# Eight-core attention chain: stacked split rows laid out by dimension, ones and pads written at the start, group matrix loaded first

## The chip, the cores and the metric

The kernel runs on all 8 cores of one Trainium2 chip. Each core works on 2 of the 16 images with its own copy of the parameters and exchanges nothing with the others. The metric is the device time of the slowest core, in microseconds; an execution was also recorded by the hardware profiler. TensorE's clock has two levels, 1.2 and 2.4 GHz; the profile gives what was granted as a share of the full one.

## What is computed

Four attention blocks follow each other on images of 128 channels and 32 x 32 = 1024 positions:

```
L0: x = x + Wo attn(q, k, v) + bo,        q, k, v from silu(group_norm(x)), 1 head of 128
L1: x = x*sigmoid(fc2 relu(fc1 mean(x))) + x;  o = attn(x), 4 heads of 32;  x = o*sigmoid(gate o) + o
L2: x = x + Wo attn(x) + bo,              8 heads of 16
L3: x = x + Wproj attn(group_norm(x)) + b, 8 heads of 16
attn: softmax(q k^T * scale) v over all 1024 positions, in float32
```

## The kernel before

A core has two slots, one for each image, and goes through 8 turns: turn t is slot t % 2 in layer t // 2. Turns 0 and 1 are layer 0, 2 and 3 layer 1, 4 and 5 layer 2, 6 and 7 layer 3. While the attention of one turn runs, the entry of the next turn (`enter`: norm or gate, projections, splitting, stacking) is woven into it by `Alongside`, which hands out its steps over the points of the attention loop. Every engine has its own program with the same points, written out by hand; order on an engine is program order, and semaphores tie the engines together. The first entry, of turn 0, stands alone ahead of the loop.

In layers 1 to 3, q and k are split into three bf16 parts each (`q_h`, `q_m`, `q_l`, `k_h`, `k_m`, `k_l`) by ScalarE, VectorE and GpSimd. The scores are then one bf16 contraction over stacked rows: six products of parts (`TERMS`, line 53), for layers 2 and 3 with 16 rows each in one stack of 96 (`SPLIT`), for layer 1 with 32 rows each in two stacks of 96. SP builds the stacks by DMA inside SBUF (`stack`, lines 795 to 802): channels are ordered by dimension and then head, so that a part, 128 rows of 1024 bf16, becomes d partitions of several heads. The row block of term i starts at partition `d * i`. A part is copied once for every term that it is in: 3 times h, twice m, once l, for q and for k, so 12 DMAs of 256 KB in each of turns 2 to 7. `rows` (804 to 824) waits for each part in turn before it issues its copies. All of them count up `rows_landed`; TensorE waits for the whole at the start of a layer 1 turn (`start`, 700 to 707), and in layers 2 and 3 ahead of `max_of_first_unit` (561), which runs matmuls of line 490 for the row maxima. VectorE reduces those (1345), the negated maxima are turned, split and brought by SP (`shift`, 826 to 832, tile `max_rows`) into two further rows of `q_rows` (96 and 97, `SPLIT:SHIFT`). The matching two rows of `k_rows` are ones, and the score matmuls of layers 2 and 3 (601) contract over 98 rows.

The ones in `k_rows`, zeros in `v_pad` and a column of ones in `v_pad` are written by GpSimd in `setup` (1014 to 1022), after its part of turn 0 is issued, with a wait behind each; ScalarE waits for all six at turn 2 (1166). In that time VectorE works on turn 0's attention (scaling of probabilities, 1457) and turn 1's entry (silu, 1403 and 1408).

At the start SP issues five loads: image 0, the columns (biases and scales), the weights of layer 0 with the group matrix `groups` as their first 128 columns, image 1, the other weights. TensorE waits for the first weights (771) before all else. The norm of turn 0 is: statistics on VectorE (1242, 1245), a matmul with `groups` for the group mean (442), warm-up matmuls on `groups` and `q0` (434), a second one for the variance, a power on GpSimd (932), then scale and bias on VectorE.

Of the kernel before, what the change touches and what calls it, by code (L numbers as in the profile page):

```python
# [36 lines left out]
BATCH, C, HW = 16, 128, 32  # L37
B = BATCH // CORES
N = HW * HW
SLOTS = B  # L40
# [12 lines left out]
TERMS = [("h", "h"), ("h", "m"), ("m", "h"), ("m", "m"), ("h", "l"), ("l", "h")]  # L53

SPLIT = len(TERMS) * DIM[2]
SHIFT = SPLIT + 2
# [65 lines left out]
def idle(n):  # L122

    for _ in range(n):
        yield
# [75 lines left out]
def slot_layer(turn):  # L201

    return turn % SLOTS, turn // SLOTS
# [32 lines left out]
def build(nc, x, p, out):  # L236

    with ExitStack() as ctx:
# [17 lines left out]
        k_rows = pair("k_rows", [128, 8, N], BF16)  # L256
        v_full = pair("v_full", [128, CH, C])
        v_pad = pair("v_pad", [128, CH, 8, 32])
# [35 lines left out]
        at, w = 0, {}  # L294
        for n, width in WEIGHTS.items():
# [41 lines left out]
            xn_ready=1, scaled=1, q_high=1, q_rest=1, q_middle=1, q_low=1, k_high=1, k_rest=1, k_middle=1, k_low=1,  # L337
            rows_landed=16, den_landed=16, inv_ready=1, inv_landed=16, pooled_ready=1, gain_ready=1, vec_did=1,
            x0=16, x1=16, stored=16, columns_in=16, first_in=16, rest_in=16, derived_ready=1, power_ready=1, pads_ready=1,
            spread_full=1, spread_taken=1, unit_scaled=1,  # L340
        )
        S = {n: sem(n) for n in EVENTS}
# [30 lines left out]
        def _(pe):  # L373
# [57 lines left out]
            def warm_up(count):  # L431

                for _ in range(count):
                    pe.matmul(mix_ps[:, 0:C], w["groups"], w["q0"], start=True, stop=True)

            def norm(turn):

# [80 lines left out]
            def enter(turn):  # L518
                s, layer = slot_layer(turn)
                if layer == 0:  # L520
                    yield from norm(turn)
                    yield from idle(SILU_STEPS)
                    yield from project(turn, 0, xn)
                if layer == 1:
                    yield from idle(MIX_STEPS)

                    pe.wait_ge(S["mix_out"], t["mix_out"].value(mixes[0]))
                    yield from out_project(turn, s, [w["o0"]], 0)
                    yield from idle(FC1_AT)

                    pe.wait_ge(S["pooled_ready"], t["pooled_ready"].next())
                    beside = use_beside(turn, "fc1")
                    pe.matmul(beside[0:32, 0:1], w["fc1"], pooled[:, :], start=True, stop=True).then_inc(S["beside_full"], 1)
                    yield from idle(FC2_AT - FC1_AT)
                    beside = use_beside(turn, "fc2")
                    pe.wait_ge(S["beside_taken"], taken.value(USE[turn, "fc1"]))
                    pe.matmul(beside[:, 0:1], w["fc2"][0:32, :], hidden[:, :], start=True, stop=True).then_inc(S["beside_full"], 1)
                    yield from idle(EXCITE_STEPS - FC2_AT)
                    yield from project(turn, 1, xn)
                    t["rows_landed"].n += 2 * len(TERMS)  # L540
                    yield from idle(SPLIT_STEPS - V_STEPS + LAND_STEPS[1])
                if layer == 2:

                    pe.wait_ge(S["mix_out"], t["mix_out"].value(mixes[0]))
                    for i, half in enumerate(HALVES):
                        beside = use_beside(turn, f"gate{i}")
                        pe.matmul(beside[:, :], w["gate"], y[s][:, half], start=True, stop=True).then_inc(S["beside_full"], 1)
                        yield from idle(2)
                    yield from idle(GATE_STEPS - 4)
                    yield from project(turn, 2, xs[s])  # L550
                    t["rows_landed"].n += 2 * len(TERMS)
                    yield from idle(SPLIT_STEPS - V_STEPS + LAND_STEPS[2])
                if layer == 3:
                    yield from finish_mix(turn, s, 2)
                    yield from norm(turn)
                    yield from project(turn, 3, xn)
                    t["rows_landed"].n += 2 * len(TERMS)
                    yield from idle(SPLIT_STEPS - V_STEPS + LAND_STEPS[3])
                if layer >= 2:

                    pe.wait_ge(S["rows_landed"], t["rows_landed"].so_far())
                    yield from max_of_first_unit(s, layer)
# [137 lines left out]
            def start(turn, first):  # L700


                s, layer = slot_layer(turn)
                pe.wait_ge(S["beside_taken"], taken.value(USE[turn, "v1"]))
                if layer == 1:
                    pe.wait_ge(S["rows_landed"], t["rows_landed"].so_far())
                scores(s, layer, 0, slot_layer(turn - 1)[1], first=first)

            def attention(turn, entry):
# [58 lines left out]
                entry.end()  # L768


            pe.wait_ge(S["first_in"], 16)
            Alongside(enter(0), ENTER_STEPS[0], 1).end()
            start(0, 0)
            whole_pass(attention, enter, finish, setup)
# [8 lines left out]
        def _(sp):  # L783
# [3 lines left out]
            first = list(WEIGHTS).index("o0")  # L787
            split = sum(list(WEIGHTS.values())[:first])
            sp.dma_start(x_in[0][:, :], x[0, :, :]).then_inc(S["x0"], 16)
            sp.dma_start(columns[:, :], p["columns"]).then_inc(S["columns_in"], 16)  # L790
            sp.dma_start(weights[:, 0:split], p["weights"][:, 0:split]).then_inc(S["first_in"], 16)
            sp.dma_start(x_in[1][:, :], x[1, :, :]).then_inc(S["x1"], 16)
            sp.dma_start(weights[:, split:], p["weights"][:, split:]).then_inc(S["rest_in"], 16)

            def stack(s, layer, rows, name, part):

                heads, d = HEADS[layer], DIM[layer]
                for i, term in enumerate(TERMS):
                    if term[name == "k"] == part:
                        r, h = (d * (i % 3), heads * (i // 3)) if layer == 1 else (d * i, 0)  # L800
                        source = (qp if name == "q" else kp)[part]
                        sp.dma_start(rows[s][r:r + d, h:h + heads, :], source[:, :]).then_inc(S["rows_landed"], 16)

            def rows(s, layer):

# [115 lines left out]
        def _(pool):  # L921
# [89 lines left out]
                entry.end()  # L1011
                tile_0[0] += STEPS[layer]

            def setup():


                pads = [(tile, value) for s in range(SLOTS)
                        for tile, value in ((v_pad[s][:, :, :, :], 0.0), (k_rows[s][SPLIT:SHIFT, :, :], 1.0),
                                            (v_pad[s][:, :, :, 16:17], 1.0))]
                for i, (tile, value) in enumerate(pads):  # L1020
                    pool.memset(tile, value).then_inc(S["pads_ready"], 1)
                    pool.wait_ge(S["pads_ready"], i + 1)

            Alongside(enter(0), ENTER_STEPS[0], 1).end()
            whole_pass(attention, enter, finish, setup)

        @block.scalar
        def _(act):  # L1030
# [131 lines left out]
            def attention(turn, entry):  # L1162
                s, layer = slot_layer(turn)
                if turn == SLOTS:

                    act.wait_ge(S["pads_ready"], 3 * SLOTS)
                steps = STEPS[layer] // UNITS[layer]
                for i in range(STEPS[layer]):
                    n = tile_0[0] + i
# [30 lines left out]
                entry.end()  # L1200


            act.wait_ge(S["columns_in"], 16)
            act.activation(squash[:, :], b["q0"], ACT.Tanh)
            Alongside(enter(0), ENTER_STEPS[0], 1).end()
# [357 lines left out]
```

## Time and profile before

| | us |
|---|---|
| median of 2 runs | 775.7 (775.28 to 776.12) |
| the profiled execution's own time | 776.68 |
| its span on the slowest core (7) | 774.8 |
| spans of the 8 cores | 766.9 to 774.8 |
| TensorE matmul busy | 664.4 (86%) |
| VectorE busy | 523.3 (68%) |
| ScalarE busy | 431.4 (56%) |
| GpSimd busy | 99.5 (13%) |
| mean granted clock, slowest core | 0.926 |

The busy shares are means over four layers with different limits. A matmul counts as busy while it is in the pipeline, so that 86% is not 86% of what TensorE could do; and at half the clock the same matmul is busy for longer. The rows below are of core 7. A landing is the time from the issue of a DMA to its last byte. "issue" in a chain or a wait is time in which the profile shows nothing that the engine waited for.

### The profile page before, as it was taken

To read this page: it belongs to the slowest core of one execution; us is meant where nothing else is said; L and a number is where in the kernel's file an instruction comes from. 1 tells how busy PE (TensorE), PEld (TensorE's weight loads), DVE (VectorE), ACT (ScalarE), POOL (GpSimd) and SP (SyncE) were. 2 spreads that over 40 slices of the span, in tenths; PEclk is the share of its full clock that TensorE was granted. 3 is DMA by queue.
4 is the path that set the end of the run, shared out by engine and by line. 5 is a ranking of instruction groups with operands and counts; after the bars stand their busy time and mean duration, and the time that the engine had idled before them with its cause. 6 is when DMAs were issued, how large, how long until landed. Compare 5 with 4: busy or idle time off the path is not lost.

```text
span 774.8 us, 8654 instructions; the slowest of 8 cores (766.9 to 774.8 us)
## 1 busy us (share of the span) xinstructions
PE 664.4 (86%) x3230; PEld 228.9 (30%) x3230; DVE 523.3 (68%) x917; ACT 431.4 (56%) x552; POOL 99.5 (13%) x91
## 2 busy tenths in 40 slices
PE   5669985998893887899799999679999949999997
PEld 4235443332230221243232233123233212323222
DVE  2772352468573788579598877659886928898661
ACT  3334263477684232577466757437657717667583
POOL 0450031005041000013000202100011300001000
PEclk9959998899997668999899999979999969999998
DMA  4000039009449000019200002910000940000000
GB/s 137 1 0 0 1 50 113 1 1 113 50 54 111 1 0 1 0 24 117 24 1 2 6 1 31 118 18 1 4 2 1 116 48 1 3 4 1 1 28 27
DMA packets 13497, 23.50 MB, mean 30 GB/s; under 512 B 3088, under 2 KB 3216, under 8 KB 13328
## 3 DMA queue, kind: packets, MB, share of 16 engines
q1 hardware_dynamic: 13456, 22.96, 22.7%
q8 instruction: 25, 0.41, 0.2%
q14 instruction: 16, 0.13, 0.1%
HBM read 2.65 MB, written 1.05 MB: 5 GB/s over the span
## 4 chain that ended last, share of the span: by engine, by line
PE 63%; DVE 13%; DMA 10%; issue 7%; ACT 4%; POOL 3%; SPq 0%; ACTq 0%; DVEq 0%; POOLq 0%
PE mix_ps L658 13%; PE side_ps L490 13%; PE score_ps L601 11%; DMA k_rows<-k_l 8%; DVE row_max L1345 6%; PE score_ps L593 4%; PE mix_ps L629 4%; PE side_ps L419 3%; DVE probs L1478 2%; PE score_ps L587 2%; PE side_ps L426 2%; PE side_ps L466 2%; PE mix_ps L647 2%; DMA q_rows<-max_rows 1%; ACT probs L1180 1%
## 5 line engine op out<-in xcount | busy, mean ns | idle before, releaser
L1345 DVE TENSOR_REDUCE row_max<-side_ps 128x1 f32<-128x512 f32 x512 | 324.5, 683 | 110.9 <-PE side_ps L490 109.9
L1186 ACT ACTIVATE probs<-score_ps 128x1024 f32<-128x1024 f32 x256 | 250.6, 1023 | 140.0 <-PE score_ps L601 139.9
L490 PE MATMUL side_ps<-k_rows,q_rows 96*128 96x512 bf16 x512 | 201.6, 397 | 49.8 <-DMA k_rows<-k_l 36.9
L601 PE MATMUL score_ps<-q_rows,k_rows 98*128 98x512 bf16 x512 | 174.9, 386 | 6.6 <-DMA q_rows<-max_rows 4.7
L1180 ACT ACTIVATE probs<-probs,row_shift 128x1024 f32<-128x1024 f32 x80 | 91.7, 1147 | 109.3 <-DVE probs L1478 109.3
L658 PE MATMUL mix_ps<-probs,v_pad 128*32 128x512 f32 x1024 | 139.0, 615 | 0.6 <-ACT probs L1186 0.6
L1478 DVE TENSOR_SCALAR_CACHE_REDUCE probs<-score_ps 128x1024 f32<-128x1024 f32 x80 | 97.0, 1219 | 49.9 <-PE score_ps L593 38.0
L490 PEld LDWEIGHTS side_ps<-k_rows,q_rows 96*128 96x128 bf16 x512 | 49.9, 98 | 214.3 <-DVE row_max L1345 111.8
L593 PE MATMUL score_ps<-k_rows,q_rows 96*128 96x512 bf16 x256 | 74.6, 414 | 11.2 <-issue 7.7
L601 PEld LDWEIGHTS score_ps<-q_rows,k_rows 98*128 98x128 bf16 x512 | 49.8, 99 | 69.7 <-issue 19.1
L960 POOL TENSOR_TENSOR y<-y,xn 128x512 f32<-128x512 f32 x12 | 15.2, 1268 | 256.1 <-ACT xn L1084 256.1
L593 PEld LDWEIGHTS score_ps<-k_rows,q_rows 96*128 96x128 bf16 x256 | 23.3, 103 | 64.3 <-issue 40.9
L658 PEld LDWEIGHTS mix_ps<-probs,v_pad 128*32 128x32 f32 x1024 | 20.3, 108 | 53.8 <-issue 44.5
L587 PE MATMUL score_ps<-k,q 128*128 128x512 f32 x64 | 34.2, 661 | 0.8 <-ACT v_full L1053 0.7
L619 PE MATMUL side_ps<-weights_sb,probs 128*128 128x128 f32 x128 | 19.4, 294 | 13.6 <-DVE probs L1457 11.2
L629 PE MATMUL mix_ps<-probs,v_full 128*128 128x512 f32 x64 | 30.7, 616 | 0.0
L1000 POOL TENSOR_TENSOR v_scaled<-v_full,row_inv 128x128 f32<-128x128 f32 x16 | 6.8, 426 | 162.5 <-DVE row_inv L1462 162.5
L647 PE MATMUL mix_ps<-probs,v_scaled 128*32 128x512 f32 x128 | 21.4, 748 | 4.2 <-POOL v_scaled L1000 4.2
L419 PE MATMUL side_ps<-xn,weights_sb 128*128 128x512 f32 x40 | 22.8, 651 | 2.5 <-ACT q L1041 1.1
L941 POOL TENSOR_TENSOR q<-q,q_h 128x512 f32<-128x512 f32 x6 | 7.0, 1159 | 127.8 <-ACT q_h L1066 127.8
L619 PEld LDWEIGHTS side_ps<-weights_sb,probs 128*128 128x128 f32 x128 | 16.2, 152 | 23.4 <-DVE probs L1457 14.5
L1153 ACT ACTIVATE y<-mix_ps 128x512 f32<-128x512 f32 x20 | 12.0, 599 | 19.0 <-PE mix_ps L629 10.7
(130 smaller groups left out, 477.5 us busy)
## 6 DMA issues: line engine op xcount, KB each, us to landing
q_rows<-q_h SPq DMA_DIRECT2D x18, 256.0 KB, 6.3
k_rows<-k_h SPq DMA_DIRECT2D x18, 256.0 KB, 9.5
q_rows<-q_m SPq DMA_DIRECT2D x12, 256.0 KB, 13.2
k_rows<-k_m SPq DMA_DIRECT2D x12, 256.0 KB, 15.9
q_rows<-q_l SPq DMA_DIRECT2D x6, 256.0 KB, 13.4
k_rows<-k_l SPq DMA_DIRECT2D x6, 256.0 KB, 17.2
weights_sb<-weights SPq DMA_DIRECT2D x1, 1232.0 KB, 11.0
x_in<-x SPq DMA_DIRECT2D x2, 512.0 KB, 5.8
```

What stands on the lines that cost most here:

```text
L419: pe.matmul(beside_at[turn, f"{name}{i}"][:, :], w[f"{name}{layer}"], src[:, half], start=True, stop=True).then_inc(S["beside_full"], 1)
L490: pe.matmul(tile[:, :], q_rows[s][0:SPLIT, h, chunk(c)], k_rows[s][0:SPLIT, h, keys], start=True, stop=True).then_inc(S["max_tile"], 1)
L587: ins = pe.matmul(tile[:, HALVES[j]], q[s][:, chunk(i)], k[s][:, HALVES[j]], start=True, stop=True)
L593: ins = pe.matmul(tile[:, keys], q_rows[s][0:L1_ROWS, a, chunk(c)], k_rows[s][0:L1_ROWS, a, keys], start=a == h, stop=a != h)
L601: ins = pe.matmul(tile[:, HALVES[j]], k_rows[s][0:SHIFT, h, chunk(c)], q_rows[s][0:SHIFT, h, HALVES[u % 2]], start=True, stop=True)
L629: ins = pe.matmul(mix_ps[:, :], v_full[s][:, c, :], probs[:, 4 * u:4 * u + 4, chunk(c)], start=c == 0, stop=c == CH - 1)
L647: ins = pe.matmul([mix_ps, side[0]][j][cols, :], v_scaled[:, c % 2, cols], probs[:, (first + h) % RING, HALVES[j]], start=c == 0, stop=c = ...
L658: ins = pe.matmul(mix_ps[32 * h:32 * h + 32, :], v_pad[s][:, c, 4 * (u // 2) + h, :], probs[:, (n - 1 + h // 2) % RING, HALVES[h % 2]], st ...
L1180: act.activation(probs[:, n % RING, :], probs[:, n % RING, :], ACT.Exp, bias=row_shift[:, i % RING:i % RING + 1], scale=-1.0, accum_out=ro ...
L1186: act.activation(probs[:, n % RING, :], score_ps[n % 2][:, :], ACT.Exp, scale=SCALE[layer]).then_inc(S["probs_ready"], 1)
L1345: vec.tensor_reduce(row_max[s][:, i:i + 1], tile[:, :], AX.X, ALU.max).then_inc(S["max_taken"], 1)
L1478: vec.tensor_scalar(probs[:, n % RING, :], score_ps[n % 2][:, :], -SCALE[0] if layer == 0 else -1.0, None, ALU.mult, ALU.min, accum_out=ro ...
```

## The change

The stacked rows go by dimension and then term: row `d * 6 + i` (layers 2 and 3) or `d * 3 + i % 3` (layer 1) instead of `16 * i + d` or `32 * (i % 3) + d`. The source, the count and the bytes of the DMAs stay. GpSimd writes zeros, column of ones and one row of ones at the very start, and SP copies that row of ones to the others of both slots by two DMAs. The columns and the group matrix are loaded by ScalarE's queue, the rest of the first weights by SP; TensorE waits for the group matrix first, and for the other weights before the first projection. The warm-up matmuls use `groups` on both sides.

```diff
             def warm_up(count):
...
-                    pe.matmul(mix_ps[:, 0:C], w["groups"], w["q0"], start=True, stop=True)
+                    pe.matmul(mix_ps[:, 0:C], w["groups"], w["groups"], start=True, stop=True)
@@ TensorE, enter
                     yield from idle(SILU_STEPS)
+                    if turn == 0:
+                        pe.wait_ge(S["first_in"], 16)
                     yield from project(turn, 0, xn)
@@ TensorE, start
                     pe.wait_ge(S["rows_landed"], t["rows_landed"].so_far())
+                if turn == 2 * SLOTS:
+                    pe.wait_ge(S["ones_landed"], 2 * 16)
@@ TensorE, before turn 0
-            pe.wait_ge(S["first_in"], 16)
+            pe.wait_ge(S["groups_in"], 16)
@@ SP
             sp.dma_start(x_in[0][:, :], x[0, :, :]).then_inc(S["x0"], 16)
-            sp.dma_start(columns[:, :], p["columns"]).then_inc(S["columns_in"], 16)
-            sp.dma_start(weights[:, 0:split], p["weights"][:, 0:split]).then_inc(S["first_in"], 16)
+            sp.dma_start(weights[:, C:split], p["weights"][:, C:split]).then_inc(S["first_in"], 16)
             sp.dma_start(x_in[1][:, :], x[1, :, :]).then_inc(S["x1"], 16)
             sp.dma_start(weights[:, split:], p["weights"][:, split:]).then_inc(S["rest_in"], 16)
+            sp.wait_ge(S["ones_ready"], 1)
+            one = k_rows[0][SPLIT:SHIFT, 0:1, :]
+            sp.dma_start(k_rows[0][SPLIT:SHIFT, 1:8, :], one.broadcast_to([2, 7, N])).then_inc(S["ones_landed"], 16)
+            sp.dma_start(k_rows[1][SPLIT:SHIFT, :, :], one.broadcast_to([2, 8, N])).then_inc(S["ones_landed"], 16)
@@ SP, stack
-                        r, h = (d * (i % 3), heads * (i // 3)) if layer == 1 else (d * i, 0)
+                        r, step, h = (i % 3, 3, heads * (i // 3)) if layer == 1 else (i, len(TERMS), 0)
                         source = (qp if name == "q" else kp)[part]
-                        sp.dma_start(rows[s][r:r + d, h:h + heads, :], source[:, :]).then_inc(S["rows_landed"], 16)
+                        sp.dma_start(rows[s][r:d * step:step, h:h + heads, :], source[:, :]).then_inc(S["rows_landed"], 16)
@@ GpSimd
-            def setup():
-                pads = [(tile, value) for s in range(SLOTS)
-                        for tile, value in ((v_pad[s][:, :, :, :], 0.0), (k_rows[s][SPLIT:SHIFT, :, :], 1.0),
-                                            (v_pad[s][:, :, :, 16:17], 1.0))]
-                for i, (tile, value) in enumerate(pads):
-                    pool.memset(tile, value).then_inc(S["pads_ready"], 1)
-                    pool.wait_ge(S["pads_ready"], i + 1)
+            def pads():
+                pool.memset(k_rows[0][SPLIT:SHIFT, 0:1, :], 1.0).then_inc(S["ones_ready"], 1)
+                pool.wait_ge(S["ones_ready"], 1)
+                for s in range(SLOTS):
+                    pool.memset(v_pad[s][:, :, :, :], 0.0).then_inc(S["pads_ready"], 1)
+                    pool.wait_ge(S["pads_ready"], 2 * s + 1)
+                    pool.memset(v_pad[s][:, :, :, 16:17], 1.0).then_inc(S["pads_ready"], 1)
+                    pool.wait_ge(S["pads_ready"], 2 * s + 2)
+            pads()
             Alongside(enter(0), ENTER_STEPS[0], 1).end()
-            whole_pass(attention, enter, finish, setup)
+            whole_pass(attention, enter, finish)
@@ ScalarE
-                    act.wait_ge(S["pads_ready"], 3 * SLOTS)
+                    act.wait_ge(S["pads_ready"], 2 * SLOTS)
@@ ScalarE, at the start
+            act.dma_start(columns[:, :], p["columns"]).then_inc(S["columns_in"], 16)
+            act.dma_start(w["groups"], p["weights"][:, 0:C]).then_inc(S["groups_in"], 16)
             act.wait_ge(S["columns_in"], 16)
```

## Rows read from the trace of the kernel before

**Rows 1.** The page's part 4: the chain that ended last.
```profile
PE 63%; DVE 13%; DMA 10%; issue 7%; ACT 4%; POOL 3%; SPq 0%; ACTq 0%; DVEq 0%; POOLq 0%
PE mix_ps L658 13%; PE side_ps L490 13%; PE score_ps L601 11%; DMA k_rows<-k_l 8%; DVE row_max L1345 6%; PE score_ps L593 4%; PE mix_ps L629 4%; PE side_ps L419 3%; DVE probs L1478 2%; PE score_ps L587 2%; PE side_ps L426 2%; PE side_ps L466 2%; PE mix_ps L647 2%; DMA q_rows<-max_rows 1%; ACT probs L1180 1%
```

**Rows 2.** Waits, whole span: total us, times, longest us.
```profile
PE side_ps L490 <- DMA k_rows<-k_l: 36.9, 3, 12.7
...
PE score_ps L593 <- issue: 7.7, 1, 7.7
...
PE score_ps L601 <- DMA q_rows<-max_rows: 4.7, 1, 4.7
```

**Rows 3.** Timeline 30 to 52 us, GpSimd and VectorE: start, duration, instruction.
```profile
30.51 1.80 POOL L1021 MEMSET v_pad<- 128x2048 f32 x1
...
32.38 6.92 POOL L1021 MEMSET k_rows<- 2x8192 bf16 x1
...
32.58 7.26 DVE L1457 TENSOR_SCALAR probs<-probs,row_inv 128x1024 f32<-128x1024 f32 x1
...
39.77 0.53 DVE L1403 TENSOR_SCALAR xn<-x_in,norm_scale,norm_bias 128x512 f32<-128x512 f32 x1
...
42.09 7.22 DVE L1403 TENSOR_SCALAR xn<-x_in,norm_scale,norm_bias 128x512 f32<-128x512 f32 x1
...
50.14 0.75 DVE L1457 TENSOR_SCALAR probs<-probs,row_inv 128x1024 f32<-128x1024 f32 x1
```

**Rows 4.** Chain in order of time, 20 to 110 us: start us, us, what.
```profile
54.03 2.04 PE side_ps L419 x2
56.08 3.41 PE score_ps L587 x4
...
76.61 1.72 PE score_ps L587 x4
...
100.74 1.05 PE side_ps L419 x2
```

**Rows 5.** Timeline from the start to 12 us, all engines.
```profile
4.86 0.34 DVE L1220 TENSOR_SCALAR worked_out<-columns_sb 128x1 f32<-128x1 f32 x4 [4.86 <-DMA columns_sb<-columns]
...
5.29 1.29 DVE L1242 BATCH_NORM_STATS2 stats<-x_in 128x6 f32<-128x512 f32 x2
6.61 0.21 DVE L1245 BATCH_NORM_AGGREGATE mv<-stats 128x2 f32<-128x12 f32 x1
...
8.21 0.59 PE L442 MATMUL side_ps<-mv,weights_sb 128*128 128x1 f32 x2 [8.21 <-DMA weights_sb<-weights]
```

**Rows 6.** Windows: busy us (x) by engine, then granted clock, DMA share, GB/s.
```profile
112.00:132.00 20.00, 14.32 (x60) 7.99 (x57) 9.38 (x14) 9.25 (x12) 7.43 (x6) 0.98 1.09 127
228.00:248.00 20.00, 11.16 (x61) 2.79 (x60) 11.21 (x22) 12.57 (x22) 6.73 (x8) 0.90 1.08 117
252.00:256.00 4.00, 2.59 (x6) 0.84 (x7) 1.38 (x2) 0.00 (x0) 0.00 (x0) 0.50 0.00 0
346.00:347.00 1.00, 1.00 (x6) 0.35 (x4) 0.80 (x2) 1.00 (x2) 1.00 (x1) 1.00 1.03 223
```

**Rows 7.** Chain again, 230 to 631 us.
```profile
233.96 18.62 DMA k_rows<-k_l
...
364.00 9.80 DMA q_rows<-max_rows
...
381.51 1.00 PE mix_ps L658 x8
...
609.70 21.00 DMA k_rows<-k_l
632.20 1.87 PE mix_ps L658 x8
```

**Rows 8.** Instructions of tile k_rows, its last line.
```profile
DMA to landing us min/median/max: 5.0/12.5/21.0
```

**Rows 9.** DMA view, 736 to 746 us: two stores of 256 KB.
```profile
GB/s 0 0 0 0 0 0 0 0 0 0 0 0 0 0 29 111 377 385 385 385 377 82 0 0 0 0 0 0 0 0 0 0 0 0 0 0 0 0 0 0
```

More of the change, by code:

```diff
@@ L339, in build @@
             x0=16, x1=16, stored=16, columns_in=16, first_in=16, rest_in=16, derived_ready=1, power_ready=1, pads_ready=1,
+            ones_ready=1, ones_landed=16, groups_in=16,
             spread_full=1, spread_taken=1, unit_scaled=1,
```

## The prediction

> **What bounds the kernel now.** I read the chain that ended last first. TensorE holds 63% of it, and DMA holds 10%, nearly all of it one tile, `k_rows<-k_l`, with 8% [rows 1]. So the kernel is bound by TensorE with holes in it, and the question is which holes this change touches. The waits view gives the holes of TensorE: three waits for `k_rows<-k_l` with 36.9 us together (turns 4, 6 and 7, some 12.3 us each), one of 7.7 us before line 593, which is the start of turn 2 (layer 1) and stands as "issue" though it is the wait for `rows_landed`, and one of 4.7 us for the shift DMA `q_rows<-max_rows` in turn 5, which queues behind the stacking DMAs [rows 2]. Together 49.3 us.
>
> The timeline near 30 to 50 us shows a second kind of hole. GpSimd writes ones into two partitions of `k_rows`, 8192 elements each, in 6.92 us; a VectorE scaling that begins 0.2 us later takes 7.26 us, where its like takes 0.75 us, and the second such fill (the same length, at 42.10) meets a TENSOR_SCALAR of 7.22 us that takes 0.53 us elsewhere [rows 3]. Both VectorE instructions lie on the chain.
>
> **The fills.** Removed from the busy stretch: two fills of 2 x 8192 and four of `v_pad`. The two VectorE instructions fall back to their plain length: 7.26 - 0.75 = 6.5 and 7.22 - 0.53 = 6.7, together 13.2 us. Nothing else is late in their place: scores and exponentials of the next tile waited for just these two. There is a second part. After the holes TensorE runs at the lower of its two levels, 1.2 GHz: two projections take 2.04 us instead of 1.05, four score matmuls 3.41 instead of 1.72 [rows 4]. That is 1.0 + 1.7 on the chain, with some 0.8 for the transposes between them by the same ratio: 3.5 us. The fills term is 16.7 us; its bounds are 13.2 (the clock is low anyway) and 17.
>
> What is added: at the start, GpSimd fills 2 x 1024 elements (6.92 / 8 = 0.9 us), then twice a large `v_pad` fill (1.80 us [rows 3]) and two small ones, an estimated 5.5 us in all, over at about 6.3 us; its next duty, the power in the norm of turn 0, comes 2 us behind the first matmul of that norm, which now begins at 8.21 [rows 5]. SP issues two more small DMAs behind its four loads, with nothing queued behind them until turn 2, some 100 us later. TensorE's new wait for `ones_landed` stands at turn 4, more than 200 us later: nothing. If the ones were late after all, one such DMA would cost what the fastest stacking DMA takes, 5.0 us [rows 8].
>
> **The head.** The first matmul of the norm needs the group matrix and waits until 8.21 us for the whole first block of weights, while its other operand is ready at 6.61 + 0.21 = 6.8 us [rows 5]. With the 64 KB group matrix on ACT's queue, the statistics set the start, so 1.4 us go, and 0.5 us more if the columns, now issued at once from ACT, land that much earlier, for VectorE starts on them at 4.86. Against it: the fills now lie at 1 to 6.3 us, where VectorE has its small TENSOR_SCALARs of 4.86 us. If one of them waits for the second large fill as line 1457 did for the ones, the statistics begin 1.0 us later and the gain shrinks to 0.4. I take 1.2 us. The rest of the first weights is needed only by the projections, 5 us after this matmul, and is at 8.21 there already. Warm-up matmuls on `groups` alone have the same shape. Head and fills together: 17.9 us.
>
> The Trainium skill, SBUF — State Buffer, "Who interferes with whom", says that VectorE's two-port modes and a GpSimd instruction take one shared port pair in turn, the later waiting for the whole of the earlier. The trace agrees with 7.26 us against 6.92, and by that rule the head is the 0.4 us case: VectorE's small scalings are of the kind that blocks.
>
> **The stacking DMAs.** Each of turns 2 to 7 issues 12 of them, 256 KB each, 3.15 MB. Before, a DMA of layers 2 and 3 writes 16 neighbouring partitions (8 x 2 KB in each), one of layer 1 writes 32. After, the same rows go to every sixth partition (layers 2, 3) or every third (layer 1), so that each spans 91 or 94 partitions. Bytes, count, size of the pieces, issue time and order are unchanged; matmuls read the same 96 rows in another order and cost the same. What may change is the rate. In the trace all 16 engines are busy in a burst, at 117 GB/s in layers 2 and 3 and at 127 in layer 1 [rows 6]. The engines themselves can do more with 2 KB pieces: a store from 128 partitions reads at 385 GB/s [rows 9], and the first microsecond of a burst runs at 223 [rows 6], before something behind the engines is full. That something is the writing into few partitions, or it is a cost of every SBUF to SBUF copy.
>
> The trace has no copy with strided rows, so I bound it. No gain: 117 and 127 stay; nothing excludes that the rate even falls. Full gain: the waits vanish. For that a burst of turn 4 must land before TensorE would stop, 252.6 - 12.3 = 240.3; the last DMA is issued at 233.96 [rows 7], and the fastest takes 5.0 us [rows 8], so 239 can be reached, at 3.15 MB / 14.5 us = 217 GB/s. Between these ends the nearest rows are the two rates: doubling the partitions written from 16 to 32 gave 8%. From 32 to a span of 91 or 94 is another 1.5 doublings, and I take 127 x 1.12, some 140 GB/s, in all layers.
>
> Each burst then shortens: layers 2 and 3 from 3.15 / 117 = 26.9 to 22.5 us, 4.4 us; layer 1 from 24.8 to 22.5, 2.3 us. TensorE waits for the last landing, so the wait shrinks by as much: turns 4, 6 and 7: 3 x 4.4 = 13.2; turn 2: 2.3; turn 3: nothing, it has no such wait. In turn 5 the shift DMA, 9.80 us from issue to landing [rows 7], stands at the end of the queue; of that burst three quarters lie behind a pause, so it comes 3.3 us earlier and 1.4 of its 4.7 us are left. After each wait TensorE sits at the 1.2 GHz level (granted 0.50) [rows 6], and eight matmuls of line 658 behind the wait of turn 5 take 1.87 us instead of 1.00 [rows 7]. Some 6 us of work at half speed cost 3 us. I give that back only in turn 5, where the idle time nearly goes; in the others 5 to 8 us of idle time remain, and in turn 5 TensorE fell to that level after 4.7. DMA term: 13.2 + 2.3 + 3.3 + 3.0 = 21.8 us.
>
> **Sum.** The profiled execution took 776.7 us (its span is 774.8), 1.0 above the median of the runs shown, 775.7. 776.7 - 17.9 - 21.8 = 737.0. Set against the median it would be 736; I say 737.
>
> **Rivals.** *Rate unchanged or nearly so.* If a copy within SBUF costs its 127 GB/s whatever it writes, as layer 1 suggests, which gains so little from twice the partitions, then layers 2 and 3 at best rise to 127: 2.1 us in each of turns 4 to 7, 8 us, or nothing. Time: 776.7 - 17.9 = 758.8 with nothing, 751 with 8 us. Against it: the first microsecond at 223.
>
> *The waits vanish.* If the few partitions written are the limit, each burst passes 217 GB/s. Then 49.3 us of waits go, and with them the slow matmuls behind five waits, 3 us each, 15 at most, less some 5 that VectorE, busy with its maxima, takes back: 59. Time: 776.7 - 17.9 - 59 = 700. For it: the store at 385 and that first microsecond. Against it: layer 1, where twice the partitions bring 8% and not 100%. The Trainium skill, SBUF — State Buffer, "Door 1: The DMA port swizzle", says that DMA bandwidth goes by how many of 16 ports the partitions reach, 16 neighbours reaching 4 ports (some 109 GB/s) and 0 to 31 eight (some 218). The trace agrees for the 16 neighbours (117) and not for 32 (127). By that rule every sixth partition reaches 13 ports with at most two rows on one, which would give the 700 us of this rival.
>
> *Slower on the other side.* The strided rows make a copy slower: its engines, which now write in turn to partitions far apart, collide more with each other or with their own reads. The place is the end of each burst, the price is the added burst length in turns 2, 4, 5, 6 and 7. It decides once five bursts lengthen by more than the 17.9 us of head and fills, 3.6 us each, that is from 3.15 / 30.5 = 103 GB/s down. At 85 GB/s a burst takes 37 us, 10 us more, in layer 1 12 us, and the time is 776.7 - 17.9 + 4 x 10 + 12 = 811, without turn 3, which may begin to wait as well. For it speaks only that no row has such a copy.
>
> *It does not do what it says*: the ones or pads still collide with VectorE, now in the head. Their place there is 5.5 us long, so at worst half of the gain of the fills is lost: 745. I count it under the first and leave it no chance of its own.
>
> **Chances.** The forecast, with rates from some 135 to 180 GB/s: 0.40, its own range 712 to 745. Waits vanish, 696 to 712: 0.24. Rate nearly unchanged, 748 to 763: 0.31. Slower strided copies: 0.05. The range 699 to 762 leaves out the last and the edges of two others. A measurement of this kernel tells about 2% from no change, 15.5 us, so the border is 760.2. Forecast and vanished waits are faster, 0.64; of the unchanged rate three quarters lie below the border: faster 0.86. The rest of it and part of the slower case: same 0.11. Slower 0.03.
>
> **What would show it.** Fills: the TENSOR_SCALARs of lines 1403 and 1457 have maxima under 1 us, and the granted clock near 36 to 60 us is at the upper level. Head: the first norm matmul begins at 6.3 to 7.8 us. DMAs: the rate in a burst of layers 2 and 3, the median landing of `k_l`, and the three waits, from 36.9 us to about 24. The forecast is wrong if that rate stays under 130 GB/s, or if it passes 200 and the waits are gone; the whole is wrong if TensorE waits for something new at the start of turn 2 or 4.

## The result

The changed kernel takes 698.25 us (median of 9 runs, 697.05 to 713.33) against 775.36 before; the ratio of the two is 0.9009, with a 95% interval from 0.8996 to 0.9021. The forecast was 737 with a range of 699 to 762: the way was right, the size was not, and the time lies just below the range. It fell where the second rival put it, 700 us, "the waits vanish". Some executions of every kernel here are some per cent longer because the cores of one die show a lower granted clock, as the one of 713.33 us, and the ratios and times compared below leave such executions, and such cores, out.

The profile after, of core 6: span, busy time by engine, the granted clock in 40 slices and the chain by engine.

```profile
span 697.1 us, 8657 instructions; the slowest of 8 cores (691.6 to 697.1 us)
...
PE 641.1 (92%) x3230; PEld 222.3 (32%) x3230; DVE 508.3 (73%) x917; ACT 430.5 (62%) x552; POOL 85.9 (12%) x90
...
PEclk9999999999998987999999999999999999999998
...
PE 73%; DVE 13%; issue 6%; ACT 5%; POOL 2%; DMA 1%; ACTq 0%; DVEq 0%; POOLq 0%
```

The span is 77.7 us shorter. Matmul busy time fell by 23.3 us (664.4 to 641.1) with the same 3230 matmuls; I put that down to the clock, now at the upper level in nearly every slice, where before a slow stretch stood behind every hole. TensorE's time without a matmul fell by the other 54.4 us, from 110.4 to 56.0. These compare the slowest core of each kernel; averaged over the eight cores, matmul busy time fell by 19 us and the time without a matmul by 57. In the chain DMA went from 10% [rows 1] to 1%.

The waits view of after, against [rows 2]: all three rows of DMA are gone. The longest of the rest that concern TensorE (total us, times, longest us):

```profile
DVE row_max L1359 <- PE side_ps L491: 60.4, 101, 6.7
...
PE side_ps L491 <- DVE row_max L1359: 12.8, 30, 2.1
...
PE side_ps L443 <- DVE mv L1259: 10.7, 4, 9.2
```

The DMA issues (count, KB each, median us to landing), and windows within three bursts (layers 1, 2 and 3; the last three columns are granted clock, DMA share and GB/s), against [rows 6]:

```profile
q_rows<-q_h SPq DMA_DIRECT2D x18, 256.0 KB, 3.8
...
k_rows<-k_l SPq DMA_DIRECT2D x6, 256.0 KB, 5.2
```

```profile
94.00:104.00 10.00, 10.00 (x38) 5.36 (x37) 8.70 (x16) 6.57 (x10) 9.17 (x7) 1.00 1.07 236
198.00:208.00 10.00, 8.71 (x47) 2.79 (x46) 8.88 (x14) 8.83 (x16) 9.60 (x9) 1.00 1.00 223
432.00:442.00 10.00, 10.00 (x58) 2.66 (x58) 9.69 (x16) 8.54 (x11) 6.78 (x6) 1.00 0.99 223
```

A last part, `k_l`, took 17.2 us to land before (median of the 6 issues) and takes 5.2. The engines are as busy as before, and the same bytes pass at 236 GB/s in layer 1 and at 223 in layers 2 and 3, where it was 127 and 117: 1.9 times as much in both. The prediction's own sign of being wrong, a rate above 200 with the waits gone, has come.

The place of the fills, timeline of VectorE against [rows 3], and the window from 36 to 56 us of after and then of the experiment `fills_late`, which has the fills back where they were:

```profile
32.95 0.75 DVE L1471 TENSOR_SCALAR probs<-probs,row_inv 128x1024 f32<-128x1024 f32 x1
33.62 0.54 DVE L1417 TENSOR_SCALAR xn<-x_in,norm_scale,norm_bias 128x512 f32<-128x512 f32 x1
...
35.95 0.54 DVE L1417 TENSOR_SCALAR xn<-x_in,norm_scale,norm_bias 128x512 f32<-128x512 f32 x1
```

```profile
36.00:56.00 20.00, 18.48 (x75) 10.34 (x73) 9.32 (x19) 10.31 (x17) 0.00 (x0) 1.00 0.00 1
```

```profile
36.00:56.00 20.00, 11.55 (x26) 6.46 (x27) 16.96 (x15) 5.79 (x9) 12.20 (x5) 0.59 0.00 0
```

Both scalings have their plain length. Without the stalls TensorE is busy for 18.5 of these 20 us at the full clock, with them for 11.6 us at 0.59.

The head, timeline against [rows 5]:

```profile
0.73 0.40 ACTq L1215 DMA_DIRECT2D columns_sb<-columns  x1
...
4.03 1.80 POOL L1030 MEMSET v_pad<- 128x2048 f32 x1
...
7.10 0.34 DVE L1234 TENSOR_SCALAR worked_out<-columns_sb 128x1 f32<-128x1 f32 x4 [7.10 <-DMA columns_sb<-columns]
...
9.21 0.56 PE L443 MATMUL side_ps<-mv,weights_sb 128*128 128x1 f32 x2 [9.21 <-DVE mv L1259]
...
20.74 0.30 PEld L590 LDWEIGHTS score_ps<-k,q 128*128 128x128 f32 x2 [0.88 <-ACT v_full L1065]
```

Here something went the other way. VectorE starts at 7.10 instead of 4.86, because the columns landed some 6.3 us after their issue and not 3.6, and the first norm matmul begins at 9.21 instead of 8.21. Of this 1.0 us, 0.4 is left at the first scores, 20.74 against 20.36. Averaged over the eight cores, the first scores come at 20.0 against 19.5 us. On every core the first norm matmul now begins 2.1 us behind VectorE's start: the group matrix no longer holds it up, as the prediction said, but the columns do.

### The profile page after: what moved, and what is told of

Its sections match the earlier page's. It is cut to its first block, busy times and chain, and to the rows that moved or that the text cites. A ratio compares the mean times of both kernels' runs of the same rounds, so it can differ in the third digit from the quotient of the medians.

```text
span 697.1 us, 8657 instructions; the slowest of 8 cores (691.6 to 697.1 us)
## 1 busy us (share of the span) xinstructions
PE 641.1 (92%) x3230; PEld 222.3 (32%) x3230; DVE 508.3 (73%) x917; ACT 430.5 (62%) x552; POOL 85.9 (12%) x90
## 3 DMA queue, kind: packets, MB, share of 16 engines
HBM read 2.65 MB, written 1.05 MB: 5 GB/s over the span
## 4 chain that ended last, share of the span: by engine, by line
PE 73%; DVE 13%; issue 6%; ACT 5%; POOL 2%; DMA 1%; ACTq 0%; DVEq 0%; POOLq 0%
PE mix_ps L661 16%; PE side_ps L491 16%; PE score_ps L604 14%; DVE row_max L1359 6%; PE score_ps L596 4%; PE mix_ps L632 4%; PE side_ps L420 4%; DVE probs L1492 3%; PE mix_ps L650 2%; PE score_ps L590 2%; PE side_ps L427 2%; PE side_ps L467 2%; PE side_ps L650 2%; ACT probs L1192 1%; ACT probs L1198 1%
## 5 line engine op out<-in xcount | busy, mean ns | idle before, releaser
L491 PE MATMUL side_ps<-k_rows,q_rows 96*128 96x512 bf16 x512 | 196.8, 387 | 15.3 <-DVE row_max L1359 12.8
L604 PE MATMUL score_ps<-q_rows,k_rows 98*128 98x512 bf16 x512 | 171.7, 380 | 1.9 <-ACT probs L1198 1.3
L661 PE MATMUL mix_ps<-probs,v_pad 128*32 128x512 f32 x1024 | 136.4, 605 | 0.6 <-ACT probs L1198 0.6
L491 PEld LDWEIGHTS side_ps<-k_rows,q_rows 96*128 96x128 bf16 x512 | 49.3, 97 | 173.8 <-DVE row_max L1359 113.0
L596 PE MATMUL score_ps<-k_rows,q_rows 96*128 96x512 bf16 x256 | 70.3, 394 | 3.5 <-DVE probs L1492 2.6
L590 PE MATMUL score_ps<-k,q 128*128 128x512 f32 x64 | 30.6, 600 | 0.8 <-ACT v_full L1065 0.7
L632 PE MATMUL mix_ps<-probs,v_full 128*128 128x512 f32 x64 | 29.3, 592 | 0.0
L420 PE MATMUL side_ps<-xn,weights_sb 128*128 128x512 f32 x40 | 21.3, 615 | 2.9 <-ACT q L1053 1.5
L622 PE MATMUL side_ps<-weights_sb,probs 128*128 128x128 f32 x128 | 17.6, 274 | 4.2 <-ACT probs L1172 4.2
L1172 ACT ACTIVATE probs<-side_ps 128x1024 f32<-128x1024 f32 x16 | 16.3, 1017 | 7.3 <-PE side_ps L622 7.0
```

What stands on the lines that cost most here:

```text
L420: pe.matmul(beside_at[turn, f"{name}{i}"][:, :], w[f"{name}{layer}"], src[:, half], start=True, stop=True).then_inc(S["beside_full"], 1)
L491: pe.matmul(tile[:, :], q_rows[s][0:SPLIT, h, chunk(c)], k_rows[s][0:SPLIT, h, keys], start=True, stop=True).then_inc(S["max_tile"], 1)
L590: ins = pe.matmul(tile[:, HALVES[j]], q[s][:, chunk(i)], k[s][:, HALVES[j]], start=True, stop=True)
L596: ins = pe.matmul(tile[:, keys], q_rows[s][0:L1_ROWS, a, chunk(c)], k_rows[s][0:L1_ROWS, a, keys], start=a == h, stop=a != h)
L604: ins = pe.matmul(tile[:, HALVES[j]], k_rows[s][0:SHIFT, h, chunk(c)], q_rows[s][0:SHIFT, h, HALVES[u % 2]], start=True, stop=True)
L632: ins = pe.matmul(mix_ps[:, :], v_full[s][:, c, :], probs[:, 4 * u:4 * u + 4, chunk(c)], start=c == 0, stop=c == CH - 1)
```

## The experiments

**Each part alone.** `layout_only` is the kernel before with the two changed lines of `stack`; `no_layout` is the changed kernel with those two lines undone; `fills_late` has GpSimd's six fills behind turn 0 again, without the ones DMAs.

```diff
-                        r, h = (d * (i % 3), heads * (i // 3)) if layer == 1 else (d * i, 0)
+                        r, step, h = (i % 3, 3, heads * (i // 3)) if layer == 1 else (i, len(TERMS), 0)
-                        sp.dma_start(rows[s][r:r + d, h:h + heads, :], source[:, :])
+                        sp.dma_start(rows[s][r:d * step:step, h:h + heads, :], source[:, :])
```

Expected of `layout_only`:

> The kernel before with only the order of the stacked rows changed. If the layout alone doubles the rate of the stacking DMAs, bursts of layers 2 and 3 run at about 224 GB/s, the three waits for k_l (36.9 us) are gone and the time is about 715 us, 775 less some 60. If the gain of the whole needed the early fills too (DMAs or TensorE helped by them), it stays above 730. The fills of ones still hold VectorE twice, 7.2 us each.

Measured: 714.4 us, ratio 0.9238 (0.9212 to 0.9264), 58.5 us less than the 772.9 that the kernel before took beside it; the ratio makes it 59 us of 775.4. In its trace TensorE has none of the waits of [rows 2] left, and a window within the burst of turn 4 has 223 GB/s.

> The changed kernel with the old order of rows: early fills, ones by DMA and group matrix first stay. If the two parts add up, about 760 us (775 less 13.2 for the fills, less some 3 for the clock behind them, plus 0.4 for the later head), with the three waits for k_l back at some 12 us each. If the fills cost more or less than their two stalls, 755 or 770.

Measured: 759.7 us, ratio 0.9817 (0.9781 to 0.9854). Its waits view shows all the holes of [rows 2] again, unchanged in size:

```profile
PE side_ps L491 <- DMA k_rows<-k_l: 36.4, 3, 12.7
...
PE score_ps L596 <- issue: 7.7, 1, 7.7
...
PE score_ps L604 <- DMA q_rows<-max_rows: 4.7, 1, 4.7
```

> The changed kernel with the fills where they were, GpSimd writing all of them behind turn 0. By the theory of the shared access, two stalls of 7.2 us and the low clock behind them come back: 698 plus 16 to 17, 714 to 715 us. If only the stalls count and TensorE keeps its clock, 711. If the early fills had no part in it, 698.

Measured: 715.2 us, ratio 0.9245 (0.9219 to 0.9270), 17 us above the changed kernel. Its timeline has both stalls again:

```profile
31.35 6.92 POOL L1025 MEMSET k_rows<- 2x8192 bf16 x1
...
31.56 7.27 DVE L1463 TENSOR_SCALAR probs<-probs,row_inv 128x1024 f32<-128x1024 f32 x1
...
41.06 7.22 DVE L1409 TENSOR_SCALAR xn<-x_in,norm_scale,norm_bias 128x512 f32<-128x512 f32 x1
```

So the layout is worth 58 to 59 us. The fills with the head are worth 13 to 14 us on top of the old layout (`no_layout`), and putting the fills back costs 17 us with the new one (`fills_late`). The product of the two single ratios is 0.907, the whole 0.901, 4.7 us less. With intervals of up to 0.004 each the parts are nearly additive; whether the whole is a little better than their product stays open.

**Which fills.** `v_pads_late` leaves the row of ones early and puts only the four `v_pad` fills behind turn 0.

```diff
+            def setup():
                 for s in range(SLOTS):
                     pool.memset(v_pad[s][:, :, :, :], 0.0).then_inc(S["pads_ready"], 1)
...
-            whole_pass(attention, enter, finish)
+            whole_pass(attention, enter, finish, setup)
```

> The changed kernel with the four v_pad fills behind turn 0 again, the row of ones still early and by DMA. If it was the long fills of k_rows that stopped VectorE, the two large v_pad fills of 1.8 us cost at most their own length where a VectorE scaling meets them: 698 to 702 us. If any GpSimd work there is what costs, 705 or more.

Measured: 698.8 and 699.9 us (the second is the profiled run); ratio 0.8975 (0.8915 to 0.9035), which holds the 0.9009. No loss is shown. The timeline shows the same stall at small size: a scaling that lies with the second large fill takes 2.42 us instead of 0.75.

```profile
31.08 1.81 POOL L1033 MEMSET v_pad<- 128x2048 f32 x1
...
33.14 2.42 DVE L1474 TENSOR_SCALAR probs<-probs,row_inv 128x1024 f32<-128x1024 f32 x1
33.21 1.80 POOL L1033 MEMSET v_pad<- 128x2048 f32 x1
```

It was thus the 6.92 us fills of 2 x 8192 that cost the 17 us: they write only two partitions, but 8192 elements in each.

`ones_early_gpsimd` asks whether the ones needed a DMA: both long fills by GpSimd, first thing.

```diff
-                pool.memset(k_rows[0][SPLIT:SHIFT, 0:1, :], 1.0).then_inc(S["ones_ready"], 1)
-                pool.wait_ge(S["ones_ready"], 1)
+                for s in range(SLOTS):
+                    pool.memset(k_rows[s][SPLIT:SHIFT, :, :], 1.0).then_inc(S["ones_ready"], 1)
+                    pool.wait_ge(S["ones_ready"], s + 1)
```

> The changed kernel with both fills of ones, 2 x 8192, done by GpSimd at the start, and no DMA of ones. GpSimd is then busy until about 19 us, and the power in the norm of turn 0, at 11.4 us now, waits for it: some 8 us more, 706. If the small scalings of VectorE at the start are stopped too, the statistics begin behind the second long fill at 15 us and the start slips by 7 to 10 us as well. If the ones DMA is what made the columns land late (7.1 us against 5.1 in the kernel with late fills), they land at 5 us here.

Measured: six cores have spans of 701.0 to 706.7 us, against 691.6 to 697.1 over all cores of the changed kernel; cores 4 and 5 are left out. The power in the norm waits for GpSimd until 19.14, against 11.40. The lines are of core 4, whose start does not differ: on core 6 the power begins at 19.13.

```profile
0.90 13.89 POOL L1024 MEMSET k_rows<- 2x8192 bf16 x2
...
19.14 0.56 POOL L938 TENSOR_TENSOR rstd<-var,power 128x1 f32<-128x1 f32 x1
```

The 7.7 us are there, and copying the ones by DMA is what avoids them. VectorE's small scalings began at 7.02 beside a fill and were not held up, with 0.34 us for four as elsewhere; so the second part of that expectation did not come, nor the third: without the DMAs of ones VectorE still started at 5.0 to 7.1 us over the cores.

**What sets the rate.** `probe` is the changed kernel with copies behind its last store: one source of 128 rows, 256 KB, four copies at a time, and only the rows written differ.

```diff
             sp.wait_ge(S["stored"], 16 * len(HALVES) * SLOTS)
+            n = 0
+            for rows, step in ((16, 1), (16, 2), (16, 3), (16, 4), (16, 6), (16, 8), (32, 1), (32, 2), (32, 3), (32, 4), (64, 1), (64, 2), (128, 1)):
+                for i in range(4):
+                    sp.dma_start((q_rows + k_rows)[i][0:rows * step:step, 0:128 // rows, :], qp["h"][:, :]).then_inc(S["probed"], 16)
+                n += 4
+                sp.wait_ge(S["probed"], 16 * n)
```

> The changed kernel with 13 groups of four copies of 256 KB behind its stores, the same source and bytes, only the rows written differ (count and step: 16 by 1, 2, 3, 4, 6, 8; 32 by 1, 2, 3, 4; 64 by 1, 2; 128 by 1). Theory of the ports: what counts is how many engines write into one group of four neighbouring partitions at a time; 16 by 1 gives some 117 GB/s, 16 by 2 already as much as 16 by 6, some 225. Theory of the span: the rate grows with the distance from first to last row; 16 by 2 stays near 127, as 32 by 1, and 16 by 6 gives 225. If the count of rows counted, 128 by 1 would be fastest and all of 16 alike.

The first issue of each of the 13 groups, in the order of the list; a group waits for the one before, so the distance of two starts is the time of 1.05 MB with its fixed part. Then windows within five groups: 16 by 1, 16 by 2, 32 by 1, 32 by 4 and the last, 128 by 1, which has no next start.

```profile
695.57 1.23 SPq L930 DMA_DIRECT2D q_rows<-q_h  x2
...
707.20 1.17 SPq L930 DMA_DIRECT2D q_rows<-q_h  x2
...
714.25 1.18 SPq L930 DMA_DIRECT2D q_rows<-q_h  x2
...
724.20 1.18 SPq L930 DMA_DIRECT2D q_rows<-q_h  x2
...
731.25 1.19 SPq L930 DMA_DIRECT2D q_rows<-q_h  x2
...
738.38 1.18 SPq L930 DMA_DIRECT2D q_rows<-q_h  x2
...
745.51 1.21 SPq L930 DMA_DIRECT2D q_rows<-q_h  x2
...
755.71 1.18 SPq L930 DMA_DIRECT2D q_rows<-q_h  x2
...
765.58 1.19 SPq L930 DMA_DIRECT2D q_rows<-q_h  x2
...
771.70 1.18 SPq L930 DMA_DIRECT2D q_rows<-q_h  x2
...
776.14 1.17 SPq L930 DMA_DIRECT2D q_rows<-q_h  x2
...
786.01 1.16 SPq L930 DMA_DIRECT2D q_rows<-q_h  x2
...
790.44 1.12 SPq L930 DMA_DIRECT2D q_rows<-q_h  x2
```

```profile
697.00:706.00 9.00, 0.00 (x0) 0.00 (x0) 0.00 (x0) 0.00 (x0) 0.00 (x0) 0.50 1.00 112
708.00:713.00 5.00, 0.00 (x0) 0.00 (x0) 0.00 (x0) 0.00 (x0) 0.00 (x0) 0.50 0.93 207
747.00:754.00 7.00, 0.00 (x0) 0.00 (x0) 0.00 (x0) 0.00 (x0) 0.00 (x0) 0.50 1.09 135
773.00:775.00 2.00, 0.00 (x0) 0.00 (x0) 0.00 (x0) 0.00 (x0) 0.00 (x0) 0.50 1.03 383
...
792.00:793.00 1.00, 0.00 (x0) 0.00 (x0) 0.00 (x0) 0.00 (x0) 0.00 (x0) 0.50 1.04 387
```

Written as a table, with the rate that is left when 1.9 us are taken off each group. The 1.9 us are an estimate: the first four windows would put the fixed part between 1.7 and 2.4 us. They have 112, 207, 135 and 383 GB/s where the table has 108, 204, 126 and 413, so its rates are good to some 8%.

| rows by step | us | GB/s | engines meeting on one port |
|---|---|---|---|
| 16 by 1 | 11.6 | 108 | 4 |
| 16 by 3 | 10.0 | 130 | 3 |
| 16 by 2, 4, 6, 8 | 7.1 | 200 to 204 | 2 |
| 32 by 1; 32 by 2; 64 by 1 | 10.2; 9.9; 9.9 | 126 to 132 | 4 |
| 32 by 3 | 6.1 | 248 | 2 to 3 |
| 32 by 4; 64 by 2 | 4.4 | 413 | 1 |
| 128 by 1 | | 387 (window) | 1 |

Neither the span nor the number of rows orders this table: 16 by 2 spans 31 rows and is as fast as 16 by 8 with 121, 16 by 3 spans 46 and is slow, 64 by 1 has a third of the rate of 64 by 2. The last column orders it. It is worked out, not measured, from two statements of the Trainium skill. SBUF — State Buffer, "Door 1: The DMA port swizzle", says that rows share one of 16 ports in groups of eight: 0 to 3 with 32 to 35, and so on. DMA: Bandwidth & Descriptors, "The descriptor swizzle", says which engine has which rows of a 128-row transfer: 0 to 3 with 32 to 35 for the first, and so on. I took the second for the source of the copies with 32 rows and more, and a row each for the 16 engines where there are 16. With that the thirteen groups fall into line. The far half of a port's rows matters: counted on four neighbouring rows alone, 16 by 2 would have two engines meet and 16 by 4 only one, and the two are equally fast; 64 by 1 would have two meet, and it is as slow as 32 by 1. The number of ports reached does not order the table either: 16 by 2 and 32 by 2 both reach 8 and have 204 and 132 GB/s. 16 by 3 and 32 by 3 both come to three engines, but in 32 by 3 they meet on a single port and for part of the copy only. The column also explains the row that misled the prediction: 32 neighbouring rows touch 8 ports, but the engines move over them in step, four at a time on one port, and the rate stays near that of 16 neighbours. Which engine took which row was not seen in a trace; this part is inferred.

**The same in the kernel.** `step2` writes every second row in layers 2 and 3, a span of only 31 rows; `mid_rate` every third there, and layer 1's old blocks; `old_layer1` changes back layer 1 alone.

```diff
-                        r, step, h = (i % 3, 3, heads * (i // 3)) if layer == 1 else (i, len(TERMS), 0)
+                        r, step, h = (i % 3, 3, heads * (i // 3)) if layer == 1 else (i % 2 + 32 * (i // 2), 2, 0)          # step2
+                        r, step, h = (32 * (i % 3), 1, heads * (i // 3)) if layer == 1 else (i % 3 + 48 * (i // 3), 3, 0)   # mid_rate
+                        r, step, h = (32 * (i % 3), 1, heads * (i // 3)) if layer == 1 else (i, len(TERMS), 0)              # old_layer1
                         source = (qp if name == "q" else kp)[part]
-                        sp.dma_start(rows[s][r:d * step:step, h:h + heads, :], source[:, :])
+                        sp.dma_start(rows[s][r:r + (d - 1) * step + 1:step, h:h + heads, :], source[:, :])                  # all three
```

> The changed kernel with every second row in layers 2 and 3: term i writes rows 32 * (i // 2) + i % 2 + 2 * d, a span of 31 rows, as wide as layer 1's old blocks of 32. Theory of shared groups of four rows: two engines meet on one group, as with every sixth row, so the bursts run at 215 to 225 GB/s, no wait for k_l comes back and the time stays at 698. Theory of the span: 127 GB/s as before in layer 1, waits of some 10 us in turns 4, 6 and 7, 740 us.

Measured: profiled run 696.9 us, ratio 0.896 (0.889 to 0.903), no wait for a stacking DMA. Its bursts of turns 4 and 6:

```profile
198.00:208.00 10.00, 8.61 (x44) 2.27 (x41) 9.00 (x16) 9.39 (x17) 8.72 (x9) 1.00 1.07 235
432.00:442.00 10.00, 9.99 (x59) 2.71 (x57) 9.67 (x16) 7.53 (x9) 5.57 (x5) 1.00 1.07 226
```

The theory of the span, which wanted 127 GB/s and 740 us, is out.

> The changed kernel with every third row in layers 2 and 3 (row i % 3 + 48 * (i // 3) + 3 * d) and the old 32 neighbouring rows in layer 1. Theory of shared ports: three engines meet on one group of four rows, as in the probe's group of 16 by 3 (1.05 MB in 9.95 us, with some 1.9 us of it fixed, 130 GB/s); bursts of layers 2 and 3 run at 125 to 145 GB/s, layer 1 at 127 again, and the arithmetic of the prediction for a middle rate is tried: waits of turns 4, 6 and 7 of 6 to 9 us each, time 698 + 7.7 + 3 for turn 2, + 3 x (8 + 3) for these, + 1 to 5 for turn 5, some 745. Theory of the span (46 rows against 91): the rate lies halfway, 170, waits of 3 us, time near 725.

Measured: 717.8 (the profiled run) to 723.8 us, ratio 0.9259 (0.9209 to 0.9310), where the ports were expected to give some 745. The waits (total, times, longest):

```profile
PE side_ps L491 <- DMA k_rows<-k_l: 8.6, 3, 3.4
PE score_ps L596 <- issue: 8.5, 2, 7.6
```

Less than expected of the waits, 8.6 us for three instead of 18 to 27. Time and waits alone come close to what the theory of the span was given here, 725 us and 3 us. The rate does not: it would be 170 GB/s throughout, and the burst of turn 6 ran at some 130 GB/s in some stretches and at 200 to 240 in others; it took 19.5 us, 160 GB/s on average. The expectation had overlooked where the second three terms lie. Worked as in the table, the terms of rows 0 to 47 have three engines meet on a port, those of rows 48 to 95 only two; half of the bytes at 130 and half at 200 GB/s is 158 on average. Which stretch belonged to which term was not checked. By the prediction's arithmetic 160 GB/s cuts that burst by 7.4 of its 26.9 us and leaves 5 us of wait; 3.4 at most were seen.

> The changed kernel with layer 1's old blocks of 32 neighbouring rows, layers 2 and 3 as changed. The wait at the start of turn 2 comes back alone: 7.6 us, and 2.9 us for the slow clock behind it, 698 + 10.5 = 708 to 709. If that wait was hidden by something else, 698 to 700.

Measured: 709.3 to 711.9 us, the profiled run 710.9, against 697.1 to 700.0 for the changed kernel: 12.5 us between the medians, 710.7 and 698.2. The ratio, 0.9134 (0.9083 to 0.9184), makes it 9.7 us, but the kernel before, its measure, scattered from 773 to 782 us beside this run; `step2` beside it took 696.9 and 697.4. After the wait of 8.9 us TensorE runs at half speed; the four matmuls of line 632 are busy for 3.60 us, later for 1.88. On the chain the eight matmuls of line 596 and these four hold 3.57 and 3.39 us, in the changed kernel 1.73 and 1.72. That is 3.5 us more, and with the wait 12.4 us, as measured:

```profile
120.48 3.57 PE L596 MATMUL score_ps<-k_rows,q_rows 96*128 96x512 bf16 x8 [8.92 <-issue]
123.84 3.60 PE L632 MATMUL mix_ps<-probs,v_full 128*128 128x512 f32 x4
```

**The head.** Columns and group matrix both on SP behind image 0 (`head_sp`, run twice), or the columns alone (`columns_sp`).

```diff
             sp.dma_start(x_in[0][:, :], x[0, :, :]).then_inc(S["x0"], 16)
+            sp.dma_start(columns[:, :], p["columns"]).then_inc(S["columns_in"], 16)
+            sp.dma_start(w["groups"], p["weights"][:, 0:C]).then_inc(S["groups_in"], 16)
...
-            act.dma_start(columns[:, :], p["columns"]).then_inc(S["columns_in"], 16)
-            act.dma_start(w["groups"], p["weights"][:, 0:C]).then_inc(S["groups_in"], 16)
```

> The changed kernel with the columns and the group matrix issued by SP behind image 0, as two DMAs, ahead of the other weights. If the second queue is what makes the columns late, they land at 4.9 us as before the change, the first norm matmul begins at 7 us instead of 9.2, and the time falls by 1 to 2 us, to 696 or 697. If the early fills or the DMAs of ones are what makes them late, they stay at 6 to 7 us and the time at 698.

Measured: lowest 697.0 us, no ratio. Its timeline, of core 2:

```profile
5.13 0.34 DVE L1234 TENSOR_SCALAR worked_out<-columns_sb 128x1 f32<-128x1 f32 x4 [5.13 <-DMA columns_sb<-columns]
...
7.29 0.59 PE L443 MATMUL side_ps<-mv,weights_sb 128*128 128x1 f32 x2 [7.29 <-DMA weights_sb<-weights]
...
19.54 0.30 PEld L590 LDWEIGHTS score_ps<-k,q 128*128 128x128 f32 x2 [0.88 <-ACT v_full L1067]
```

> The changed kernel with only the columns moved back to SP, behind image 0; the group matrix stays on ScalarE's queue. If any load on the second queue slows the start, image 0 or the columns still land at up to 7 us on some cores and the time is 698. If it was the columns' own place that made them late, VectorE starts at 5 us on all cores and the time is 696 to 697.

Measured: profiled run 698.3 us, ratio 0.8989 (0.8916 to 0.9062), which settles nothing of the time. VectorE started at 5.7 to 7.2 us over the 8 cores: with the group matrix alone on the second queue the columns are late too.

> The same kernel as head_sp, columns and group matrix both on SP behind image 0, for a ratio with an interval. VectorE starts at 5 us on all cores, first scores at 19.5 us against 20.7, so 0.2% under the changed kernel: ratio 0.898 to 0.900 to the kernel before against 0.901.

Measured: ratio 0.8955 (0.8882 to 0.9027), lowest 696.8. The changed kernel's lowest was 697.1. VectorE started at 4.7 to 5.6 us on all cores. The head is shorter: averaged over the eight cores, the first scores come at 19.1 us in both runs of this kernel, against 20.0 in the changed kernel and 19.5 before. The interval of the ratio holds the changed kernel's 0.9009, so that a shorter time is not shown.

## Why the prediction was wrong

*What bounds the kernel, and which holes.* Right: the waits of 49.3 us and the stalls of 13.2 us are gone, and no other hole had a large part in the gain. The clock behind these holes had; it stands below.

*Fills, 16.7 us.* Right: 17 us by `fills_late`; by `no_layout`, with the old layout, 13 to 14 us with the head's loss in it. The clock behind the stalls belongs to it, as the two windows of 36 to 56 us show.

*Head, a gain of 1.2 us.* Wrong in sign: a loss of 0.4 us at the first scores. I had let the columns land 0.5 us sooner on ScalarE's queue and looked for a danger in the fills. The fills held up nothing; the columns came later when two queues issued together, and were in time again with both loads on SP's queue (`head_sp`). "VectorE's small scalings are of the kind that blocks" did not show either: `ones_early_gpsimd` has them beside a fill, undisturbed.

*The rate after, 140 GB/s.* This is the step that failed. It was read off two rows, 117 GB/s with 16 neighbouring rows and 127 with 32, as if twice the rows had bought 8%. `probe` has 108 to 135 GB/s for 16, 32 and 64 neighbouring rows, and by the working above they are one case, four engines on one port; what parts the rates is how the engines' writes fall on the ports, not how many rows there are. The better witness was the store at 385 GB/s [rows 9]: nothing in the engines themselves held them to 117. That the first microsecond of a burst ran at 223 [rows 6], the rate of the new layout, is chance: a burst starts above its later rate with the new layout too, with 307 GB/s from 433 to 434 us against 223 after it.

*The DMA term, 21.8 us.* Mis-sized with it: 58 to 59 us by `layout_only`. In the forecast I gave the slow matmuls back once, for turn 5, as the idle time would remain elsewhere; with all five waits gone they came back behind each, 3.5 us in `old_layer1`. The rival with vanishing waits gave 59 us for the term and 700 us in all. Its total fits better than its parts, which is luck in some measure: with fills and head it has 64 us of idle time (49.3, 13.2 and 1.2) and 13.5 us of slow clock (10 and 3.5), where the cores show 57 and 19 us on average.

*The chances.* The rule of the port groups stood beside the right rival, and I discounted it because it gave 218 GB/s for layer 1, without asking which engines write where at one time. The rival had 0.24; the forecast's own stretch, 712 to 745 us, had 0.40.

## What to carry to other kernels

When many DMAs fill a few partitions, ask which engines write to the same port at the same time, and count the rows 32 further on with their neighbours. A stride nearly doubled the rate at the same bytes here, and in the probe a copy to 32 or 64 rows that steps over all 128 was three times as fast as one to neighbouring rows. A wait that is removed gives back, beside itself, the slow matmuls behind it: some 3.5 us beside 8.9 here. And two measurements that differ little do not show that the quantity between them does not matter: they may both stand on the same other limit.

## What was not expected of the hardware

With columns and group matrix on ScalarE's queue, VectorE began its work, which waits for the columns, at 4.9 to 7.2 us over the cores of the changed kernel, at 4.9 to 5.7 before the change and at 4.7 to 5.6 in `head_sp_again`. In the kernels with that queue in use the spread followed neither the DMAs of ones nor the early fills (4.4 to 7.4 in `fills_late`, which has neither, 4.2 to 5.8 in `old_layer1`, which has both); what in the second queue causes it was not found.
